# The last layer of a four-layer mixture kernel in 32 groups, four of them with two experts each, in float32 with column tiles

## The edit

The last layer runs in 32 groups. 28 hold two batches of one expert. Every eighth group is "mixed": it holds any two batches, each with its own expert. A mixed group's weights are loaded by SyncE as they are (six pieces of 512 KB), are not split, and multiply in float32, each batch as a column tile of 64 on its half of the rows. There are no empty halves, so the output has no spare rows. The bias rows lie by expert, in one order of loads, ahead of the last stores of the stage before; there are four result buffers; and the indices of a group are read by SyncE and ScalarE in one call, without a check of their bounds. The routing gets some more small operations on VectorE.

```diff
-G3 = (NB + E) // 2
+G3 = NB // 2
+NMIXED3 = E // 2
+FULL3 = G3 - NMIXED3
+NRESULT = 4
+NGATHER = G3 // NMIXED3
+MIXED = NGATHER - 1
-        result = [FS[:, 2048:2304], FS[:, 2304:2560]]
+        result = [FS[:, 2048:2304], FS[:, 2304:2560]] + [routing[:, D * k:D * (k + 1)] for k in (3, 4)]
...
+        def table_values(engine, at, top):
+
+            return nc.values_load_multi_w_load_instructions(
+                at, engines=[engine.engine], min_val=0, max_val=top,
+                skip_runtime_bounds_check_because="the routing bounds what the table holds")[1]
...
-            load_bias3((0, 1, 2, 3, 4, 7), bias3_in)
-            sp.wait_ge(x1_done, NU - 1)
-            load_bias3((5,), bias3_in)
+            load_bias3()
...
-                batches = [sp.value_load(source[0:1, bass.ds(SLOTS0 + 2 * i + j, 1)], min_val=0, max_val=NB - 1)
-                           for j in range(2)]
+                batches = table_values(sp, source[0:1, bass.ds(SLOTS0 + first_slot(r, q), 2)], NB - 1)
...
-            def put(i, p):
-                batches = [sp.value_load(dest3[0:1, bass.ds(2 * i + j, 1)], min_val=0, max_val=NB + SLOTS3 - 1)
-                           for j in range(2)]
+            def put(r, q):
+                i, p = NGATHER * r + q, q % NRESULT
+                batches = table_values(sp, source[0:1, bass.ds(SLOTS0 + first_slot(r, q), 2)], NB - 1)
...
+                for k in pieces:
+                    m, j = k // 2, k % 2
+                    e, = table_values(sp, chosen_mixed[0:1, bass.ds(2 * r + j, 1)], E - 1)
+                    src = w3[bass.ds(e, 1), :, m * PIECE:(m + 1) * PIECE].rearrange("a p n -> p (a n)")
+                    sp.dma_start(mixed_w[k], src).then_inc(mixed_w_in[m], 16)
...
+            with sp.Fori(0, NMIXED3 - 1) as r:
                 for q in range(NGATHER):
-                    put(NGATHER * ring + q, q % 2)
-                    gather(NGATHER * ring + q + NGATHER, q)
+                    put(r, q)
+                    gather(r + 1, q)
+                    if q < 3:
+                        load_mixed(r, (3 + q,))
+                    elif q == MIXED - 1:
+                        load_mixed(r + 1, (0,), up_gate_free=NGATHER * r + MIXED + 1)
+                    elif q == MIXED:
+                        load_mixed(r + 1, (1, 2), down_free=NGATHER * r + MIXED + 2)
...
+            def mixed_product(ps, stationary, at, n, c, last):
+
+                for j in range(2):
+                    half = slice(S * j, S * (j + 1))
+                    mm = pe.matmul(ps[half, 0:n], chunk(stationary, c)[:, half], mixed_w[2 * at + j][:, c * n:(c + 1) * n],
+                                   start=False, stop=last, skip_group_check=True)
+                return mm
...
+                if e is None:
+                    for ps, k, pre, done in ((up3_ps[p], 0, up_pre, up3_done), (gate3_ps[p], 1, gate_pre, gate3_done)):
+                        pe.wait_ge(mixed_w_in[k], 32 * r + 32)
+                        pe.wait_ge(pre, i + 1)
+                        for c in range(DC):
+                            mm = mixed_product(ps, x3f, k, 512, c, c == DC - 1)
+                        mm.then_inc(done, 1)
+                    return
...
+                if e is None:
+                    pe.wait_ge(mixed_w_in[2], 32 * r + 32)
+                    pe.wait_ge(out_pre, i + 1)
+                    for c in range(4):
+                        mm = mixed_product(ps, h3f, 2, D, c, c == 3)
+                    mm.then_inc(down3_done, 1)
+                    return
...
+                if q == MIXED:
+                    act.activation(h3f[:, 0:D], turnh_ps[:, 0:D], ACT.Copy).then_inc(h3h_done, 1)
+                else:
+                    act.activation(h3h, turnh_ps[:, :], ACT.Copy).then_inc(h3h_done, 1)
...
-                    dve.wait_ge(out_done[q % 2], 16 * (i - q % 2))
-                TT(result[q % 2], out3_ps[q % 2][:, 0:D], gathered[q], ALU.add).then_inc(y_done, 1)
+                    dve.wait_ge(out_done[q % NRESULT], 32 // NRESULT * (i - q % NRESULT))
+                TT(result[q % NRESULT], out3_ps[q % 2][:, 0:D], gathered[q], ALU.add).then_inc(y_done, 1)
...
-    out = nc.dram_tensor("out_rows", (NB + SLOTS3, S, D), F32, kind="ExternalOutput").ap()
+    out = nc.dram_tensor("out_rows", (NB, S, D), F32, kind="ExternalOutput").ap()
```

## The program it belongs to

```python
x = x + L0(x, cond_8, ...)     # top 2 of 8 gated MLPs, and a shared one
x = x + L1(x, cond_8, ...)     # weights mixed for each batch from 8
x = x + L2(x, cond_8, ...)     # a base matrix and a low-rank mix
expert = argmax(cond_8, axis=-1)                   # (64,), 8 experts
up   = einsum('bsd,bhd->bsh', x, W_up[expert])   + b_up[expert][:, None, :]    # 256 -> 512
gate = einsum('bsd,bhd->bsh', x, W_gate[expert]) + b_gate[expert][:, None, :]  # 256 -> 512
out  = einsum('bsh,bdh->bsd', silu(up) * gate, W_down[expert]) + b_down[expert][:, None, :]
x = x + out
```

## The kernel as it stood

| | before |
|---|---|
| time, median of 3 runs | 1258.02 us (1258.01 to 1258.64) |
| the profiled execution: its time, its span | 1253.87 us, 1252.2 us |
| TensorE (PE) busy | 1216.2 us, 97% |
| VectorE (DVE) busy | 726.4 us, 58% |
| ScalarE (ACT) busy | 475.5 us, 38% |
| GpSimd (POOL) busy | 468.4 us, 37% |
| stretch 1060 to 1080: PE busy, moved by DMA | 17.54 of 20 us, 184 GB/s |
| stretch 1100 to 1120 | 18.99 of 20 us, 126 GB/s |
| stretch 1140 to 1160 | 19.94 of 20 us, 130 GB/s |
| stretch 1180 to 1200 | 19.86 of 20 us, 50 GB/s |
| stretch 1220 to 1240 | 19.81 of 20 us, 47 GB/s |

### Profiler output for the unedited kernel

The page is one execution under the profiler, slowest core; times in us unless marked ns, Lnnn a source line. Parts: engine busy times, 40 slices in busy tenths (PEclk is TensorE's granted clock), DMA queues, the critical chain, the costliest instruction groups (busy, mean ns, idle before and its releaser), DMA issues.

```text
span 1252.2 us, 27660 instructions
## 1 busy us (share of the span) xinstructions
PE 1216.2 (97%) x7456; PEld 1066.8 (85%) x7457; DVE 726.4 (58%) x1279; ACT 475.5 (38%) x889; POOL 468.4 (37%) x297
## 2 busy tenths in 40 slices
PE   8998999999999999999999999999999998999998
PEld 7898998888888888888888888899999987777887
DVE  6889776556565565565656565555555554333333
ACT  5365522232232322222232232343344334555564
POOL 2177588118062071441718350100000028848500
PEclk9999999999999999999999999999999998999999
DMA  7187862103121021120303120253334354534311
GB/s 219 40 275 269 291 200 80 50 13 100 30 77 52 13 80 50 46 84 13 116 14 112 38 59 17 51 148 93 102 108 113 90 209 134 153 113 118 93 51 40
DMA packets 130997, 123.83 MB, mean 99 GB/s; under 512 B 64512, under 2 KB 114944, under 8 KB 128896
## 3 DMA queue, kind: packets, MB, share of 16 engines
q1 hardware_dynamic: 117264, 73.33, 20.2%
q0 software_dynamic: 13680, 49.81, 13.0%
HBM read 97.42 MB, written 25.69 MB: 98 GB/s over the span
## 4 chain that ended last, share of the span: by engine, by line
PE 81%; SPq 7%; DVE 5%; issue 3%; DMA 1%; POOL 1%; ACT 1%; DVEq 0%; ACTq 0%; POOLq 0%
PE bank L586 15%; PE bank L588 15%; PE bank L587 15%; PE bank L642 10%; PE bank L623 5%; PE bank L641 4%; PE bank L950 3%; PE bank L814 2%; SPq L372 2%; PE bank L693 2%; PE bank L971 2%; SPq L367 2%; SPq L380 2%; PE bank L695 2%; PE bank L694 2%
## 5 line engine op out<-in xcount | busy, mean ns | idle before, releaser
L432 POOL TENSOR_TENSOR W<-raw,one 128x1024 fp32r<-128x1024 f32 x79 | 150.3, 1903 | 585.4 <-PE bank L642 349.6
L1514 DVE TENSOR_TENSOR FS<-bank,FS 128x512 f32<-128x512 f32 x200 | 138.1, 691 | 189.9 <-PE bank L588 162.8
L1029 ACT ACTIVATE FS<-bank 128x512 f32<-128x512 f32 x200 | 119.4, 597 | 321.8 <-PE bank L588 321.6
L586 PE MATMUL bank<-W,RS 128*128 (+1 forms) x576 | 224.8, 390 | 2.0 <-DVE W L1609 1.6
L588 PE MATMUL bank<-W,RS 128*128 (+1 forms) x576 | 224.4, 390 | 0.0
L587 PE MATMUL bank<-W,RS 128*128 (+1 forms) x576 | 224.2, 389 | 0.0
L642 PE MATMUL bank<-W,RS 128*128 x544 | 216.2, 419 | 0.0
L434 POOL TENSOR_TENSOR W<-raw,W 128x1024 fp32r<-128x1024 f32 x79 | 191.9, 2430 | 6.2
L1582 DVE SCALAR_TENSOR_TENSOR acc<-bank,weight,acc 64x256 f32 x272 | 131.6, 484 | 73.3 <-issue 35.7
L1036 ACT ACTIVATE RS<-bank 128x512 fp32r<-128x512 f32 x144 | 86.0, 598 | 172.5 <-PE bank L623 172.5
L586 PE MATMUL bank<-RS,W 128*128 128x256 f32 x448 | 129.1, 288 | 0.0
(11 more groups left out here) (194 smaller groups left out, 2108.9 us busy)
## 6 DMA issues: line engine op xcount, KB each, us to landing
raw<-in_w POOLq DMA_DIRECT2D x87, 512.0 KB, 4.1
mixes<-acc SPq DMA_DIRECT2D x16, 1024.0 KB, 6.0
W<-mixes SPq DMA_DIRECT2D x16, 1024.0 KB, 6.1
FS<-in_xT SPq DMA_DIRECT2D x200, 64.0 KB, 2.5
acc<-in_b SPq DMA_DIRECT2D x8, 640.0 KB, 8.4
acc<-x SPq DMA_DIRECT2D x72, 64.0 KB, 2.1
out_rows<-FS SPq DMA_DIRECT2D x72, 64.0 KB, 2.0
acc<-in_x SPq DMA_DIRECT2D x32, 128.0 KB, 4.0
```

The source lines that it names most:

```text
L432: pool.tensor_tensor(hi, raw[:, k, :], ones_like(PIECE), ALU.mult).then_inc(done, 1)
L586: pe.matmul(ps, ah, bh, start=(i == 0), stop=False)
L1029: act.activation(gl[h], gate_ps[h][:, :], ACT.Gelu_apprx_tanh).then_inc(gelu_done, 1)
L1514: TT(hid[h], up_ps[h][:, :], gl[h], ALU.mult).then_inc(hid_done, 1)
```

## Measured

The edit saved 2.9% of the run time.

| | before | after |
|---|---|---|
| time, median of 4 runs | 1258.33 us (1258.01 to 1259.71) | 1221.78 us (1220.76 to 1222.90) |
| ratio after / before | | 0.9709, 95% interval 0.9694 to 0.9724 |
| the profiled execution: its time, its span | 1253.87 us, 1252.2 us | 1221.87 us, 1220.3 us |
| PE busy | 97% | 98% |
| first up and gate product of the last layer | 1049.55 us | 1052.95 us |

The change is worth 36.5 us by the medians, 15.5 more than forecast. The two profiled executions lie 31.9 us apart by their spans: the last layer is 35.3 us shorter, and what lies ahead of it 3.4 us longer. The profiled execution of the kernel before took 4.5 us less than the median of its timed ones, so the profiles show less of a difference than the times.

A forecast was written before the change was run, and what follows sets the result against it. Last layer bound by two close limits, the SyncE queue (5.51 us a step) and TensorE (5.15 us). Terms -21 + 4.6 - 8.6 = -25 us, or about -18 us if the queue binds; taken -21 us: 1237 us, range 1228 to 1247.

The forecast's parts named there:

- TensorE's floor: Last layer, once the gathers are over: 12 steps take 61.75 us on TensorE, 5.15 us each.
- The bound: Last layer: two limits close together, SyncE's store and gather at 5.51 us a step and TensorE at 5.15 us.
- The size of the queue's release: Last layer: if the SyncE queue stops binding, 24 steps gain 0.36 us each, 8.6 us.
- this case (-25 us): Last layer: the SyncE queue stops binding, and the sum is -21 + 4.6 - 8.6 = -25 us.
- a queue that goes on binding (-18 us): Last layer: the SyncE queue binds at 5.6 us, longer mixed steps hide behind it, the stage loses about 18 us.
- Four groups less: Last layer: four of 36 steps removed, 21 us at 5.3 us each, all on the path.
- The mixed groups: Last layer: four steps become float32 with column tiles, adding 1.1 us to each, 4.6 us in all.
- The queue with the weight loads: Last layer, SyncE: cheaper index reads and four buffers, but six 512 KB loads per eight steps; 5.2 to 5.6 us a step.
- The slower ending that was named: Last layer: index reads no cheaper, weight loads add about 1 us a step; ends near 1261 us; chance of slower 0.04.
- The routing: Early in the kernel: the longer routing arithmetic may cost 1 to 2 us.

## Review

### Why the prediction was wrong: TensorE's floor and the queue's cost were misread

**The main cause of the outcome** is that SyncE's index reads lost their check of bounds: that is worth about 21 of the 36.5 us by itself, and without it the rest is worth 3.7 us. The last layer of the kernel before was limited by the SyncE queue, at 5.5 us a step, while TensorE needs 4.85 us. With the one-call unchecked reads put alone into the kernel before, it took 1236.6 us where it had taken 1258.3 us, 21.7 us less; with two calls left and only the check gone, 1236.5 us. With the whole change but the old checked reads for SyncE's stores and gathers, the kernel took 1254.0 us, against 1221.8 us. Behind the short reads, the rest of the change, four groups less above all, is worth 14.4 us: the groups pay because the queue was freed with them.

**The bound.** The prediction said that the queue and TensorE are two close limits, 5.51 us and 5.15 us a step. The first is right; the second, TensorE's floor, is the first step that failed: it is 4.85 us. 5.15 us was taken from the last twelve steps of the chain of waits of before, on the ground that the gathers were over and the chain lay on TensorE. The gathers were not over: SyncE's timeline of before has them up to 1221 us,

```profile
1208.46 1.23 SPq L380 DMA_DIRECT2D out_rows<-FS  x2
1211.00 1.22 SPq L372 DMA_DIRECT2D acc<-x  x2
1213.54 1.36 SPq L380 DMA_DIRECT2D out_rows<-FS  x2
```

and it comes round in 5.08 us there, 5.5 us a little earlier. In the same stretch, 1180 to 1245 us, VectorE still waited 24.1 us for stores:

```profile
DVE FS L1799 <- DMA out_rows<-FS: 24.1, 9, 3.3
```

So only single steps of before showed TensorE's own rate. They were there to be read: the first down products of that stretch lie 4.85 us apart, and then the products last longer and the steps with them.

```profile
1181.45 1.44 PE bank L971 x12
...
1186.29 1.44 PE bank L971 x12
...
1191.14 1.61 PE bank L971 x12
...
1196.51 1.69 PE bank L971 x12
```

In the kernels with short reads and 36 groups 4.85 us is the step nearly throughout, and in the changed kernel it is the step of every plain group.

**The size of the queue's release.** Forecast: 24 steps x 0.36 us = 8.6 us, if the queue stops binding. Measured, with the short reads alone: 21.7 us. That is 13.1 us more, and the main part of the 15.5 us by which the forecast was short. The misread floor accounts for most of it: with 4.85 us, 24 steps gain 0.66 us each and the last twelve 0.30 us each, 19.4 us. The forecast of -21 us was also set between this case (-25 us) and that of a queue that goes on binding (-18 us), and only the first came about.

**Four groups less.** Forecast 21 us, at 5.3 us each. With the queue out of the way they are worth 4 x 4.85 = 19.4 us, near enough. That is worked out from the step; four groups less were not tried by themselves.

**The mixed groups.** Forecast 1.1 us more for each, 4.6 us in all; measured 1.55 us, 6.2 us in all. The difference of the products, forecast from layer 1, came out well: up and gate 3.58 against 2.76 us, down 1.88 against 1.44 us, together 1.26 us. There is some luck in it: the mixed products had been put at 5.85 us and the plain ones at 4.7 us, from sums of busy time, and both were 0.4 to 0.5 us too high. The 0.30 us that were missed are two transposes behind them, 0.37 against 0.22 us for the two of the gathered rows and 0.59 against 0.44 us for the four of the hidden rows. The timeline of the changed kernel shows the two column tiles of a down product at the same time, one from each expert's weights:

```profile
1136.54 0.38 PE L993 MATMUL bank<-FS,routing 128*64 128x256 f32 x1
...
1136.55 0.38 PE L993 MATMUL bank<-raw,routing 128*64 128x256 f32 x1
...
1136.76 0.38 PE L993 MATMUL bank<-FS,routing 128*64 128x256 f32 x1
```

A pair of records comes every 0.215 us, 0.11 us each. The Trainium skill, TensorEngine Tiling (Array Packing), section Theoretical Speedup, gives a small dimension of up to 64 a speedup of up to 2. This trace agrees so far as the two tiles run side by side, starting 0.01 us apart; no run has the same product without tiles, so the speedup itself is not measured.

**The queue with the weight loads** is the second step that failed. The prediction put it at 5.2 to 5.6 us a step, which is more than TensorE's real 4.85 us, so such a queue would still have bound. Measured in the changed kernel with two result buffers: 4.1 us for a store and a gather, 5.0 to 5.3 us with one load, 6.5 us with two, 4.9 us in the mean of eight steps. TensorE needs 40.35 / 8 = 5.04 us there, so the queue just keeps up. Four buffers carry TensorE over the long steps: it is busy without a break from 1060 to 1180 us. With two buffers the changed kernel took 1229.7 us, 8.0 us more, of which only 2.6 us lies behind the first down product, where the buffers matter.

**The slower ending that was named**, a queue at 6.5 us a step for 24 steps, ending near 1261 us, was the right mechanism: with the checked reads back the queue took 6.5 to 6.6 us in the steps with one load and 5.5 to 5.6 us in those without, 6.3 us in the mean of eight, and the kernel 1254.0 us. What the prediction lacked was that the reads of two indices get 0.7 us cheaper; no row of before shows what an unchecked read takes.

**The routing.** Forecast 1 to 2 us. Measured by the stretch of 40 to 50 us, in which VectorE does the routing: TensorE is busy for 6.9 us in the changed kernel,

```profile
40.00:50.00 10.00, 6.87 (x43) 5.73 (x43) 8.92 (x43) 2.41 (x5) 0.00 (x0) 0.99 0.00 0
```

and for 9.1 us in the kernel before.

```profile
40.00:50.00 10.00, 9.08 (x61) 7.56 (x60) 9.10 (x40) 2.13 (x5) 0.00 (x0) 1.00 0.19 47
```

The changed kernel with two result buffers and the one with the old reads show 6.6 and 6.9 us, and the four others with the old routing 9.05 to 9.1 us: about 2.3 us of idle TensorE. Behind these 3 us of idle time the granted clock of the changed kernel was 0.67 in the stretch 50 to 60 us (1.00 is 2.4 GHz, so a part of it ran at 1.2 GHz). With two result buffers it was 1.00, so that fall is not in every profile.

**The sum.** Short reads -21.7, four groups -19.4, mixed groups +6.2, routing +2.3: -32.6 us of the measured -36.5. The rest, about 4 us, was not tried by itself; most of it lies at the two ends of the last layer. From the first up and gate to the first down product it is 1060.62 - 1052.95 = 7.7 us in the changed kernel and 1060.31 - 1050.56 = 9.8 us in the kernel before with both the reads and the buffers. There the chain of waits runs through the last store of the stage before (4.06 us) and a gather behind it (4.17 us), and in the changed kernel through TensorE; which part of the change does this is open. From the first down product to the last it is 154.0 us in the changed kernel and 168.6 us in the other, 1.4 us more of a difference than the sum has. A part of that is the last interval between two down products, 3.1 against 3.8 us: the last group is mixed, and its hidden rows are copied in two halves by two engines, which is argued and not tried. ScalarE's shorter index reads and the order of the bias loads are in this rest as well.

### What to carry to other kernels

A floor taken from a stretch needs a look at every queue in that stretch: that the chain of waits passes through an engine doesn't show that the engine sets the pace, while a step time that repeated to 0.01 us did in these kernels. Where a queue reads indices for its DMAs, count the gaps between its issues as well as the issues; taking the check of bounds out of the four reads of a step was worth more here (21.1 us) than taking out a ninth of the layer's steps (19.4 us, worked out from the step). Deeper buffers bridge uneven steps (2.6 us, at most 8, in the changed kernel, whose queue has long and short ones) and only postpone a mean that is too high (7.8 us in the kernel before, used up after 18 groups).

### What the runs showed of the hardware

On SyncE the gap ahead of a gather, with its two indices to read, was 1.51 us with two checked reads, 0.98 us with two unchecked ones and 0.80 us with both in one call, beside 1.22 us for the issue of two DMAs of 64 KB. In the kernel before, the issue and the reads of such a pair take 2.74 us, 1.37 us for each DMA, whose data landed 2.0 to 2.1 us after its issue. The Trainium skill, DMA: Bandwidth & Descriptors, section Issuing engines are not separate DMA queues, calls the time to initiate a DMA on the sequencer "usually small relative to the DMA itself"; for these transfers, with two checked index reads ahead of each pair, the measurement says otherwise, and the sequencer's time set the pace of the layer in the kernel before.
